# Last stage of a residual graph network: other engines for the second batch norm and the layer norm's variances

### Which function is being tuned?

```python
def _batchnorm(x, gamma, beta):                      # over batch and nodes
    mu = jnp.mean(x, axis=0)
    var = jnp.var(x, axis=0)
    return (x - mu) * jax.lax.rsqrt(var + EPS) * gamma + beta

def _L1_gnn_ref(features, A, W1, b1, g1, be1, W2, b2, g2, be2):
    ...
    h = jax.nn.relu(_batchnorm(x @ W1.T + b1, g1, be1))
    out = h @ W2.T + b2
    out = _batchnorm(out, g2, be2)                   # the second batch norm
    return out.reshape(b, n, -1)

x = _layernorm(x + _L0_gnn_ref(...), axis=-1)        # graph layer and LSTM, 64 x 128 x 128
x = _layernorm(x + _L1_gnn_ref(...), axis=-1)        # the last layer norm, the kernel's output
```

### What does the change do?

The second batch norm's groups 0 to 7 go to ScalarE and 14 and 15 to VectorE; GpSimd keeps 8 to 13. The first group is done in one piece of 512 columns where it was four of 128. The second round of the last layer norm is two units of two groups where it was one of four, so there are seven units. The variances of all units but the first and the last are formed by GpSimd in four small operations. VectorE forms the plain inverse of a variance with the unit's factors, where it did so right behind the variance. The orders on ScalarE and VectorE are new.

```diff
--- before.py
+++ after.py
@@ -245,7 +245,8 @@
         centre_step, ident_r_ready = sem("centre_step"), sem("ident_r_ready")
         x1_hi_ready, x1_split = sem("x1_hi_ready"), sem("x1_split")
         bn2_dve, bn2_act, bn2_pool, sum_done = sem("bn2_dve"), sem("bn2_act"), sem("bn2_pool"), sem("sum_done")
-        ln2_step, ln2_var, ln2_sd, ln2_ready = sem("ln2_step"), sem("ln2_var"), sem("ln2_sd"), sem("ln2_ready")
+        ln2_step, ln2_sd, ln2_ready = sem("ln2_step"), sem("ln2_sd"), sem("ln2_ready")
+        ln2_var, ln2_var_pool, var_step, sum_stats = sem("ln2_var"), sem("ln2_var_pool"), sem("var_step"), sem("sum_stats")
         out_act, out_dve, out_saved = sem("out_act"), sem("out_dve"), sem("out_saved")
 
         ihw = lambda p: p - 1
@@ -295,7 +296,8 @@
             return bank[(4 if r % 2 == 0 else 0) + q]
 
 
-        LAST_LN = ((0, range(2)), (0, range(2, Q)), (1, range(Q)), (2, range(Q)), (3, range(2)), (3, range(2, Q)))
+        LAST_LN = ((0, range(2)), (0, range(2, Q)), (1, range(2)), (1, range(2, Q)), (2, range(Q)), (3, range(2)),
+                   (3, range(2, Q)))
         DVE_LAST = (11, 15)
 
         def normalised(r, q):
@@ -304,13 +306,12 @@
             by_dve = sum(d < n for d in DVE_LAST)
             return (out_dve, by_dve + 1) if n in DVE_LAST else (out_act, n - by_dve + 1)
 
-        BN2_DVE, BN2_ACT, BN2_POOL = (0, 2), (1, 3, 4, 5, 6, 7, 14, 15), tuple(range(8, 14))
+        BN2_ACT, BN2_POOL, BN2_DVE = tuple(range(8)), tuple(range(8, 14)), (14, 15)
 
         def bn2_ready(n):
-
-            if n in BN2_POOL:
-                return bn2_pool, BN2_POOL.index(n) + 1
-            return (bn2_act, BN2_ACT.index(n) + 1) if n in BN2_ACT else (bn2_dve, GB + BN2_DVE.index(n))
+            for done, own in ((bn2_act, BN2_ACT), (bn2_pool, BN2_POOL), (bn2_dve, BN2_DVE)):
+                if n in own:
+                    return done, own.index(n) + 1
 
         def x1_ready(r, q):
 
@@ -423,6 +424,19 @@
             for n in BN2_POOL:
                 nc.gpsimd.tensor_scalar(outT[:, grp(n)], outT[:, grp(n)], bnsm[:, 6, 2:3], bnsm[:, 7, 2:3],
                                         ALU.mult, ALU.add).then_inc(bn2_pool, 1)
+
+
+            for i, (r, qs) in enumerate(LAST_LN[1:-1]):
+                own = slice(qs.start * GB, qs.stop * GB)
+                me, qe, qo = (lnst[:, r % 2, own, k] for k in (1, 2, 5))
+                sq, ssq, v = (lnsm[:, r % 2, k, own] for k in (1, 2, 5))
+                pool.wait_ge(sum_stats, r * Q + qs.stop)
+                nc.gpsimd.tensor_tensor(ssq, qe, qo, ALU.add).then_inc(var_step, 1)
+                nc.gpsimd.tensor_tensor(sq, me, me, ALU.mult).then_inc(var_step, 1)
+                pool.wait_ge(var_step, 3 * i + 2)
+                nc.gpsimd.tensor_scalar(ssq, ssq, 1.0 / P, EPS, ALU.mult, ALU.add).then_inc(var_step, 1)
+                pool.wait_ge(var_step, 3 * i + 3)
+                nc.gpsimd.tensor_tensor(v, ssq, sq, ALU.add).then_inc(ln2_var_pool, 1)
 
         @block.tensor
         def _(pe):
@@ -688,11 +702,8 @@
                         pe.wait_ge(*normalised(r - 2, q))
                         add_x1_parts(r, q)
                     n = r * Q + q
-                    if n:
-                        pe.wait_ge(*bn2_ready(n))
+                    pe.wait_ge(*bn2_ready(n))
                     for k in range(GB):
-                        if n == 0:
-                            pe.wait_ge(bn2_dve, k + 1)
                         last = nc.tensor.matmul(sum_bank(r, q)[:, k * P:(k + 1) * P],
                                                 outT[:, n * NT + k * P:n * NT + (k + 1) * P],
                                                 centre[:, :], start=False, stop=k == GB - 1)
@@ -893,7 +904,10 @@
             def last_root(u):
                 r, qs = LAST_LN[u]
                 own = slice(qs.start * GB, qs.stop * GB)
-                act.wait_ge(ln2_var, u + 1)
+                if 0 < u < len(LAST_LN) - 1:
+                    act.wait_ge(ln2_var_pool, u)
+                else:
+                    act.wait_ge(ln2_var, 2 if u else 1)
                 nc.scalar.activation(lnsm[:, r % 2, 6, own], lnsm[:, r % 2, 5, own], ACT.Sqrt).then_inc(ln2_sd, 1)
 
             def scale_group(u, q):
@@ -905,28 +919,30 @@
                                                 ACT.Copy, scale=lnsm[:, r % 2, 4, c:c + 1])
                 last.then_inc(out_act, 1)
 
-            for n in (1, 3, 4, 5, 6, 7, 14):
+            for n in range(6):
                 second_norm(n)
             last_root(0)
-            second_norm(15)
+            second_norm(6)
             scale_group(0, 0)
+            second_norm(7)
             scale_group(0, 1)
             last_root(1)
             scale_group(1, 2)
+            last_root(2)
             scale_group(1, 3)
-            last_root(2)
+            scale_group(2, 0)
+            last_root(3)
+            scale_group(2, 1)
+            scale_group(3, 2)
+            scale_group(3, 3)
+            last_root(4)
             for q in range(Q - 1):
-                scale_group(2, q)
-            last_root(3)
-            scale_group(2, Q - 1)
-            scale_group(3, 0)
-            scale_group(3, 1)
-            last_root(4)
-            scale_group(3, 2)
-            scale_group(4, 0)
+                scale_group(4, q)
             last_root(5)
-            scale_group(4, 1)
-            scale_group(5, 2)
+            scale_group(5, 0)
+            scale_group(5, 1)
+            last_root(6)
+            scale_group(6, 2)
 
         @block.vector
         def _(dve):
@@ -1275,18 +1291,17 @@
                 V.tensor_scalar(outT[:, own], outT[:, own], bnsm[:, 6, 2:3], bnsm[:, 7, 2:3],
                                 ALU.mult, ALU.add).then_inc(bn2_dve, 1)
 
-            for k in range(GB):
-                second_norm(slice(k * P, (k + 1) * P))
-            second_norm(grp(2))
+            for n in BN2_DVE:
+                second_norm(grp(n))
 
             ln2 = Steps(dve, ln2_step)
 
-            def last_stats(u, *groups):
-                r, _ = LAST_LN[u]
+            def last_stats(r, *groups):
                 for q in groups:
                     dve.wait_ge(sum_done, r * Q + q + 1)
                     for k in range(GB):
-                        ln2.then(V.bn_stats(lnst[:, r % 2, q * GB + k, :], sum_bank(r, q)[:, k * P:(k + 1) * P]))
+                        last = V.bn_stats(lnst[:, r % 2, q * GB + k, :], sum_bank(r, q)[:, k * P:(k + 1) * P])
+                    last.then_inc(sum_stats, 1)
 
             def last_variance(u):
 
@@ -1294,24 +1309,22 @@
                 own = slice(qs.start * GB, qs.stop * GB)
                 me, qe, qo = (lnst[:, r % 2, own, k] for k in (1, 2, 5))
                 sq, ssq, v = (lnsm[:, r % 2, k, own] for k in (1, 2, 5))
-                ln2.settle()
+                dve.wait_ge(sum_stats, r * Q + qs.stop)
                 ln2.then(V.scalar_tensor_tensor(out=ssq, in0=qe, scalar=EPS * P, in1=qo, op0=ALU.add, op1=ALU.add))
                 ln2.then(V.tensor_tensor(sq, me, me, ALU.mult))
                 ln2.settle()
                 V.scalar_tensor_tensor(out=v, in0=ssq, scalar=1.0 / P, in1=sq, op0=ALU.mult,
                                        op1=ALU.add).then_inc(ln2_var, 1)
-                dve.wait_ge(ln2_var, u + 1)
-                inverse(ln2, v, lnsm[:, r % 2, 3, own])
-
             def last_factor(u):
                 r, qs = LAST_LN[u]
                 own = slice(qs.start * GB, qs.stop * GB)
-                t, f, sd = (lnsm[:, r % 2, k, own] for k in (3, 4, 6))
+                t, f, v, sd = (lnsm[:, r % 2, k, own] for k in (3, 4, 5, 6))
                 dve.wait_ge(ln2_sd, u + 1)
                 if r >= 2 and qs.start == 0:
                     dve.wait_ge(*normalised(r - 2, Q - 1))
+                inverse(ln2, v, t)
+                ln2.then(V.reciprocal(f, sd))
                 ln2.settle()
-                ln2.then(V.reciprocal(f, sd))
                 ln2.then(V.scalar_tensor_tensor(out=t, in0=t, scalar=0.5, in1=sd, op0=ALU.mult, op1=ALU.mult))
                 ln2.settle()
                 V.scalar_tensor_tensor(out=f, in0=f, scalar=0.5, in1=t, op0=ALU.mult,
@@ -1327,29 +1340,25 @@
 
             last_stats(0, 0, 1)
             last_variance(0)
-            last_stats(1, 2)
+            last_stats(0, 2)
             last_factor(0)
-            last_stats(1, 3)
-            last_variance(1)
-            last_stats(2, 0)
+            last_stats(0, 3)
+            last_stats(1, 0, 1)
             last_factor(1)
-            last_stats(2, 1, 2, 3)
-            last_variance(2)
-            last_stats(3, 0)
+            last_stats(1, 2, 3)
             last_factor(2)
-            last_stats(3, 1, 2, 3)
-            last_variance(3)
-            last_stats(4, 0)
+            last_stats(2, 0, 1)
             last_factor(3)
-            scale_group(3, 3)
-            last_stats(4, 1)
-            last_variance(4)
-            last_stats(5, 2)
```

(11 more changed lines are left out.)

### Where does the old version spend its time?

One profiled execution on the slowest core, in us unless ns is written; L12 is line 12 of the kernel. 1 busy time (PEld: TensorE's weight loads), 2 busy tenths in 40 slices (PEclk: granted clock), 3 DMA queues, 4 the chain that ended last, 5 costly groups with the idle time before them and its releaser, 6 DMA issues.

```text
span 420.9 us, 5792 instructions
## 1 busy us (share of the span) xinstructions
PE 408.1 (97%) x2082; PEld 329.0 (78%) x2082; DVE 327.3 (78%) x720; ACT 292.3 (69%) x532; POOL 47.2 (11%) x61
## 2 busy tenths in 40 slices
PE   8999999999999999999999999999999999899982
PEld 8999899987777888999998888888777665344782
DVE  4677767678768877877777788879799797597895
ACT  1465566668766867667776655566789988794776
POOL 1830000000000000000000000000470000580400
PEclk9999999999999999999999999999999999999997
DMA  8330210000810000000000000000000000000036
GB/s 295 144 101 1 63 39 2 2 0 0 338 62 2 1 0 2 0 0 2 1 2 0 1 2 0 0 2 0 0 2 2 1 0 2 1 0 0 2 150 249
DMA packets 5931, 15.45 MB, mean 37 GB/s; under 512 B 784, under 2 KB 1296, under 8 KB 5520
## 3 DMA queue, kind: packets, MB, share of 16 engines
q1 hardware_dynamic: 5616, 14.83, 9.6%
q10 hardware_dynamic: 288, 0.26, 0.2%
HBM read 10.90 MB, written 4.19 MB: 36 GB/s over the span
## 4 chain that ended last, share of the span: by engine, by line
PE 61%; DVE 24%; ACT 11%; issue 2%; DMA 1%; DVEq 0%; ACTq 0%
PE bank L437 12%; PE bank L441 12%; PE bank L438 12%; PE bank L447 7%; PE bank L655 7%; PE bank L597 5%; DVE lnst L1289 3%; PE bank L571 3%; DVE cell L1062 2%; DVE hbuf L1075 2%; ACT gg L766 2%; DVE x_res L1096 2%; DVE ynat L986 2%; DVE gi L1060 2%; ACT gi L709 1%
## 5 line engine op out<-in xcount | busy, mean ns | idle before, releaser
L766 ACT ACTIVATE gg<-cell 128x512 f32<-128x512 f32 (+1 forms) x50 | 30.6, 613 | 58.8 <-DVE cell L1062 42.6
L437 PE MATMUL bank<-h_hi,lw_lo 128*128 128x512 f32 (+1 forms) x182 | 70.7, 388 | 0.0
L441 PE MATMUL bank<-h_lo,lw_hi 128*128 128x512 f32 (+1 forms) x182 | 70.6, 388 | 0.0
L438 PE MATMUL bank<-h_hi,lw_hi 128*128 128x512 f32 (+1 forms) x182 | 70.5, 388 | 0.0
L437 PE MATMUL bank<-hs_hi,lw_lo 128*128 128x512 f32 (+1 forms) x128 | 49.6, 388 | 0.2 <-DVE hs_hi L1088 0.2
L709 ACT ACTIVATE gi<-bank,lbias 128x512 f32<-128x512 f32 (+1 forms) x66 | 44.1, 668 | 8.2 <-PE bank L441 6.2
L441 PE MATMUL bank<-hs_lo,lw_hi 128*128 128x512 f32 (+1 forms) x128 | 49.1, 384 | 0.0
L438 PE MATMUL bank<-hs_hi,lw_hi 128*128 128x512 f32 (+1 forms) x128 | 48.9, 382 | 0.0
L709 ACT ACTIVATE go<-bank,lbias 128x512 f32<-128x512 f32 (+1 forms) x66 | 44.6, 676 | 0.0
L709 ACT ACTIVATE gg<-bank,lbias 128x512 f32<-128x512 f32 (+1 forms) x66 | 44.3, 671 | 0.0
L406 POOL TENSOR_SCALAR x<-x,lnsm 128x128 f32<-128x128 f32 x16 | 13.3, 843 | 275.1 <-DVE lnsm L1124 275.1
(11 more groups left out here) (135 smaller groups left out, 795.6 us busy)
## 6 DMA issues: line engine op xcount, KB each, us to landing
x_res<-xs_dram SPq DMA_DIRECT2D x2, 2048.0 KB, 11.0
out_dram<-x SPq DMA_DIRECT2D x16, 256.0 KB, 2.0
xt_in<-xT_dram SPq DMA_DIRECT2D x15, 256.0 KB, 3.5
lw_raw<-lw_dram SPq DMA_DIRECT2D x1, 1536.0 KB, 8.3
mats<-mats_dram SPq DMA_DIRECT2D x1, 384.0 KB, 5.2
lw_raw<-lw_dram SPq DMA_DIRECT2D x1, 256.0 KB, 5.0
xt_in<-xT_dram ACTq DMA_DIRECT2D x1, 192.0 KB, 3.7
mats<-mats_dram SPq DMA_DIRECT2D x1, 192.0 KB, 3.5
```

The lines of the kernel that those rows point to most:

```text
L437: nc.tensor.matmul(out, lw_lo[:, wk, cols], hi, start=start, stop=False)
L438: nc.tensor.matmul(out, lw_hi[:, wk, cols], hi, start=False, stop=False)
L441: return nc.tensor.matmul(out, lw_hi[:, wk, cols], lo, start=False, stop=stop)
L766: nc.scalar.activation(gg[:, s, 0:n], cell[:, s, 0:n], ACT.Tanh).then_inc(w.tanh_ready, 1)
```

### What were the times without the change?

| | us |
|---|---|
| kernel before, median of 3 runs | 422.24 (422.09 to 423.08) |
| the profiled execution's own time | 423.09 |
| its span | 420.9 |
| last scaling on ScalarE ends, from the span's start | 418.1 |

### What happened to the run time?

Change in run time: +0.51%.

| | us |
|---|---|
| kernel after, median of 14 runs | 424.21 (423.8 to 426.32) |
| kernel before beside it, median of 14 runs | 422.33 (421.99 to 423.35) |
| ratio after / before | 1.0051, 95% interval 1.0041 to 1.006 |
| the profiled execution of after, its own time and span | 426.32, 424.5 |

What follows compares the result with a forecast made beforehand. ScalarE was taken to become the bound: round 2's factors at 411.1, then a tail of 3.25 + 0.9 + 2.2 + 0.85 + 1.15 = 8.35 us, ending 1.35 us later at 419.45, so 423.6 us; range 422.0 to 424.9.

Steps and rivals of the forecast that it cites:

- a tail bound by ScalarE: From round 2's factors, ScalarE's six groups with roots behind three and two scalings take 8.35 us (7.1 before), ending 1.35 us later.
- almost no gain ahead of it: Before the tail, eight groups of statistics and three units of factors bring round 2's factors at 411.1, against 410.97 before.
- the scaling behind the second root: ScalarE does scaling, batch norm 7, scaling, then the second root; its factors are ready at 402.7, VectorE free 0.75 us sooner.
- The relief of VectorE: Last stage: about 2.0 us of old units' variances leave VectorE, a seventh unit adds some 0.6; alone it brings 1.5 us.
- the other side: Faster case: VectorE does not wait for the roots, its whole 1.5 us relief reaches the end, 420.7 us; chance of faster 0.16.
- two normalised groups: Last stage: the change was said to take two normalised groups from VectorE; a normalised group costs ScalarE 0.80 us.
- The first factors: Start of the last stage: first factors at 398.8, against 399.05 before; first statistics may start 0.3 us earlier.
- GpSimd's variances: Middle units' variances on GpSimd: about 1 us a unit by guess, hidden behind the waits for ScalarE.
- The last store: After the last scaling: no term of its own; last scaling at 419.45, 1.35 us later, was taken to give 423.6 us.

### Why was the prediction right, and where its terms were wrong?

The prediction was 423.6 us, slower by 1.35 us; measured were 424.21 us against 422.33, 1.88 us slower, inside its range. It had two parts, a tail bound by ScalarE and almost no gain ahead of it. In the traces the last scaling ends 1.88 us later in the stage. Of that 1.09 us is the tail, mainly because two roots stand behind too many scalings, and 0.79 us lies ahead of it, where only 0.13 had been forecast. A tail forecast 0.14 us too long made up for a little of that, which is luck.

**The main cause, the order of roots and scalings at the end, was read rightly.** From the factors of round 2 ScalarE has six groups to scale in both kernels. Before it took 7.12 us. In the new order the root of the first unit of round 3 stands behind three scalings and that of the second behind two, and after each ScalarE waits 0.74 us for VectorE's factors. The forecast was 8.35 us, the trace has 8.21. With nothing but these two roots moved ahead, each behind one scaling, the tail was 6.51 us and the kernel took 422.95 us, 1.26 us less than the kernel after; this tail is also shorter than the 7.12 us of the kernel before. That is the proof: moving two tiny operations in an in-order program took back two thirds of the loss.

**The stretch ahead of the tail was mis-sized, because a wait was left out.** The prediction said that VectorE, held up by the second root, would bring the factors of round 2 only 0.13 us later than before. They came 0.79 us later. The start was right: on the clock of the trace before, the scaling behind the second root starts at 402.67 us, where 402.7 had been forecast, and VectorE waited 0.66 us for that root. From there to the scaling of round 2 the forecast had 8.4 us and the trace has 9.11. The difference, to 0.01 us, is the time in which VectorE waited for TensorE's sums of groups 12 and 13, 0.25 and 0.47 us. The prediction has no term for TensorE at all. ScalarE did the batch norm of group 7 behind its first scaling, and TensorE stood idle 0.92 us for it and from then on worked without a gap, at 1.35 us a group. Group 7's sum alone was not late for VectorE, which was at the statistics of group 5 then; but the 0.92 us pass on to every sum behind it, and at group 12 VectorE had caught up. With that batch norm alone moved ahead of the scaling, the factors of round 2 came 1.19 us sooner and the kernel took 423.11 us. That move also brought the second root 0.6 us sooner and ended VectorE's wait for it, so it is the waits in the trace of the kernel after, more than this time, that name TensorE.

The late batch norm is one part of this. Another is in VectorE's order. Before, VectorE formed the factors of round 2 behind the statistics of group 12, and did group 13 afterwards; the change puts group 13's statistics ahead of these factors. From the trace of the kernel before (L696 is TensorE's sum of group 13, L1289 the statistics of groups 12 and 13, L1314 the first operation of the factors):

```profile
409.51 0.82 DVE L1289 BATCH_NORM_STATS2 lnst<-bank 128x6 f32<-128x128 f32 x4
...
409.54 1.05 PE L696 MATMUL bank<-centre,outT 128*128 128x128 f32 x8
...
410.46 0.25 DVE L1314 RECIPROCAL lnsm<-lnsm 128x16 f32<-128x16 f32 x1
...
411.59 0.88 DVE L1289 BATCH_NORM_STATS2 lnst<-bank 128x6 f32<-128x128 f32 x4
```

TensorE started this sum 17.06 us from ScalarE's first batch norm, and in the kernel after at 16.60, so it was not late against the kernel before; what was new is that the factors waited for it. In the kernel after VectorE had group 12's statistics at 411.04 us and the root at 411.23, and took the factors up at 412.3. By an estimate from these rows, the factors would have come about 1.1 us sooner with group 13 left behind them. No run tried that.

**The relief of VectorE was real and did not reach the end.** With the middle variances put back on VectorE the kernel took 425.21 us, 1.0 us slower. The work that VectorE lost was worth that much, about half of the 2.0 us by which the old units' variances had been priced; the rest turned into waits. With the two roots and the batch norm of group 7 all moved ahead the kernel took 421.75 us, ratio 0.9985 to the kernel before (0.9975 to 0.9996), and there the chain ran through TensorE from its first product of the stage to the statistics of group 13. So with group 13's statistics ahead of the factors, the work taken off VectorE brought this stretch only 0.38 us (18.51 to 18.13 us from the first batch norm) before TensorE's own work ended it, not the 1.5 us that the prediction named as the other side. The prediction also counted two normalised groups as taken from VectorE. It still does two, groups 14 and 15 in place of 0 and 2; what it lost there is 0.85 us (2.24 to 1.39), by doing a whole group in one piece where it was four. The sum of 1.5 us did not use them.

**The first factors.** They came 0.11 us sooner than before; 0.25 had been forecast. Statistics began 0.24 us sooner (2.13 us from ScalarE's first batch norm, 2.37 before), the first unit's variance took 0.28 us longer (1.12 us, 0.84 before), and the factors behind it 0.14 us less. In the timeline of the kernel after (L425 is GpSimd's batch norm, L1313 and L1316 are the variance's first and last operation):

```profile
393.88 4.98 POOL L425 TENSOR_SCALAR outT<-outT,bnsm 128x512 f32<-128x512 f32 x6 [14.84 <-DVE bnsm L1259]
...
397.76 0.36 DVE L1313 SCALAR_TENSOR_TENSOR lnsm<-lnst 128x8 f32<-128x8 f32 x1
...
398.25 0.63 DVE L1316 SCALAR_TENSOR_TENSOR lnsm<-lnsm 128x8 f32<-128x8 f32 x1
```

The same two operations take 0.17 us each in the last unit, when GpSimd is idle. Here the second ends at 398.88, just as GpSimd's six batch norms end (393.88 + 4.98 = 398.86). Before it was the same: 0.55 us to 397.51, with GpSimd busy to 397.49. The Trainium skill, page "SBUF — State Buffer", section "Who interferes with whom", has a VectorE instruction with two SBUF inputs contend with a GpSimd instruction that reads SBUF, and calls the contention an exclusive lock. Both traces agree with it, 0.4 us of wait before and 0.65 after; no run here took GpSimd's batch norms away to test it.

**GpSimd's variances** were guessed at 1 us a unit and hidden. The first took 0.95 us (401.14 to 402.09), and only the root of round 2 ever waited for one, 0.50 us, at a time when ScalarE had nothing else to do. The Trainium skill, page "Perfetto Trace Analysis", section "Optimizing Scalar/DVE Operations", holds that work may be moved off a saturated VectorE, but that a move to GpSimd might not help since the two share a port. Here the move helped by 1.0 us, with operations of 8 or 16 columns.

**The last store** was taken as unchanged, and was not: from the end of the last scaling to the end of the span it is 2.79 us before and 3.2 us after (421.32 to 424.5). In the four other kernels it is 3.2 to 3.4 us. The cause stays open. The last scalings of VectorE and ScalarE end 0.45 us apart in the kernel after and 0.8 us apart before, but with the last two roots moved ahead they are 0.64 us apart and the time is 3.37 us, the longest, so how close the two last stores come does not explain it alone.

### What carries over to other kernels?

When an engine is relieved, price the stretch again for each of the others, with all their work in order: here TensorE's sums became the bound once the factors were 0.38 us sooner, so most of the 2 us taken from VectorE could not pay. Look also at what a reordering puts ahead of a result that others wait for: here the factors came to wait for one more group. A tiny operation that others wait for (a root of 8 columns) was best placed behind one long one at most; placing two of them further back cost 1.3 us of 424. And an input that is late for an engine without slack is not hidden because its own consumer comes late: it shifts everything that the engine does afterwards.

### What did the runs show of the hardware?

GpSimd did an elementwise operation of 128x8 in 0.20 us and a dependent chain of four in 0.95 us, against 0.47 us for VectorE's three. Some of VectorE's small operations with both inputs in SBUF stretched from 0.17 us to 0.36, 0.55 and 0.63 us while GpSimd ran its batch norms, and the longest in each trace ended within 0.02 us of GpSimd's last one. Not each of them stretched: before, the one at 396.76 took 0.17 us, with GpSimd busy to 397.49.
